# Turned probabilities: one PSUM copy by Scalar, masks by Vector and GpSimd from SBUF

## What was changed

The turned probabilities are no longer read from PSUM by the two masks. ACT copies the bank (128 x 512 floats) into a new SBUF buffer `turned`, at the head of its slot, before the other items of the slot and before the exponentials. DVE makes own_T from `turned` and POOL makes prev_T from it. `turned` is one buffer: the copy of unit U waits for both masks of unit U-1. PE turns unit U when unit U-1 has been copied (before: masked), and its products with V wait for both masks. On POOL the masks lie between the normalisations, and the rounding rest of w_h behind the last of them.

```diff
+    turned, _ = put("turned", [P, GH, P], x_at)
...
 @block.gpsimd
+            def prev_of(U):
+                gp.wait_ge(turned_out, U + 1)
+                gp.wait_ge(pv_done, CREDIT + U - 1)
+                nc.gpsimd.tensor_tensor(by_query(U, prev_T[U % 2]), by_query(U, turned), for_query(U, prev_mask),
+                                        ALU.mult).then_inc(prev_masked, 1)
-            for U in range(UNITS):
+            for U in range(UNITS + LAG_T):
+                if U >= LAG_T:
+                    prev_of(U - LAG_T)
+                if U >= UNITS:
+                    continue
                 gp.wait_ge(inv_ready, U + 1)
                 nc.gpsimd.tensor_tensor(probs[U % 4][:, :, :], probs[U % 4][:, :, :],
...
 @block.scalar
             for s, row in enumerate(rows):
+                if 0 <= s - LAG_T < UNITS:
+                    U = s - LAG_T
+                    act.wait_ge(turn_done, CREDIT + U + 1)
+                    act.wait_ge(own_masked, U)
+                    act.wait_ge(prev_masked, U)
+                    nc.scalar.activation(turned[:, :, :], turn_bank, ACT.Copy).then_inc(turned_out, 1)
                 for item in row:
                     if item.kind == "oT" or item.kind in SOON:
                         emit(item)
...
 @block.vector
             def mask(U):
-                dve.wait_ge(turn_done, CREDIT + U + 1)
+                dve.wait_ge(turned_out, U + 1)
                 dve.wait_ge(pv_done, CREDIT + U - 1)
...
-                nc.vector.tensor_tensor(of_rows(own_T[U % 2][:, :, :]), of_rows(turn_bank), allowed(own_mask), ALU.mult)
-                nc.vector.tensor_tensor(of_rows(prev_T[U % 2][:, :, :]), of_rows(turn_bank), allowed(prev_mask), ALU.mult)\
-                    .then_inc(masked, 1)
+                nc.vector.tensor_tensor(by_query(U, own_T[U % 2]), by_query(U, turned), for_query(U, own_mask), ALU.mult)\
+                    .then_inc(own_masked, 1)
...
 @block.tensor
             def turn_probs(U):
                 pe.wait_ge(norm_done, U + 1)
-                pe.wait_ge(masked, 1 + U)
+                pe.wait_ge(turned_out, U)
...
             def probs_v(U):
-                pe.wait_ge(masked, 1 + U + 1)
+                pe.wait_ge(own_masked, U + 1)
+                pe.wait_ge(prev_masked, U + 1)
```

More of the change, by code:

```diff
@@ L295, in block_kernel @@
         turn_done = sem("turn_done")
-        masked = sem("masked")
+        turned_out = sem("turned_out")
+        own_masked = sem("own_masked")
+        prev_masked = sem("prev_masked")
         pv_done = sem("pv_done")
@@ L390, in block_of, with by_query, for_query @@
             return UNIT_LIST[U][0]
+        def by_query(U, t):
+            return t[:, :, :].rearrange("p r (g q) -> p (r g) q", q=WARM) if block_of(U) == 0 else t[:, :, :]
+        def for_query(U, mask):
+            return mask[:, P - WARM:P].unsqueeze(1).to_broadcast([P, GH * DC, WARM]) if block_of(U) == 0 else \
+                mask[:, :].unsqueeze(1).to_broadcast([P, GH, P])
         def units_through(j):
@@ L871, in then @@
                 dve.wait_ge(setup_dve, step[0])
-            dve.sem_inc(masked, 1)
             dve.sem_inc(o_ready, 1)
```

## The program it belongs to

```python
def reference(x, cond, w_cond, w_qkv, w_out, Wx, Wh, b, W1, b1, W2, b2):    # x: (2, 2048, 512) f32
    x = x + attn(cond_mod(x, cond), w_qkv, w_out)
    x = x + ffn(rnn(x, cond, Wx, Wh, b), W1, b1, W2, b2)

def attn(x, w_qkv, w_out):        # 16 heads of 32, blocks of 128 queries, keys of this and the previous block
    base = (tj >= ti + 1) & (tj <= ti + 128)      # ti: query 0..127, tj: key 0..255 (previous block, own block)
    scores = einsum("bhnqd,bhnkd->bhnqk", qb, k_kv) / sqrt(32)
    attn = softmax(where(band_mask, scores, -1e30))
    return einsum("bhnqk,bhnkd->bhnqd", attn, v_kv) @ w_out

def rnn(x, ...):                  # h_t = tanh(x_t Wx + b + h_{t-1} Wh), a scan over the tokens
def ffn(h, ...):                  # relu(h W1 + b1) W2 + b2
```

## Baseline

| | |
|---|---|
| median of 3 runs | 386.75 us (386.57 to 400.3) |
| profiled execution, its own time | 386.68 us |
| span of its slowest core (core 2) | 384.9 us |
| spans of the 8 cores | 382.4 to 384.9 us |
| busy over the span: PE, PEld, DVE, ACT, POOL | 94%, 84%, 64%, 45%, 12% |

### One profiled run, no edit

The page is one execution under the profiler, slowest core; times in us unless marked ns, Lnnn a source line. Parts: engine busy times, 40 slices in busy tenths (PEclk is TensorE's granted clock), DMA queues, the critical chain, the costliest instruction groups (busy, mean ns, idle before and its releaser), DMA issues.

```text
span 384.9 us, 7107 instructions; the slowest of 8 cores (382.4 to 384.9 us)
## 1 busy us (share of the span) xinstructions
PE 363.5 (94%) x2710; PEld 322.4 (84%) x2710; DVE 248.1 (64%) x749; ACT 173.1 (45%) x592; POOL 45.5 (12%) x56
## 2 busy tenths in 40 slices
PE   1999989999999889999999999999999999999992
PEld 1699868797778669999999999999998888888871
DVE  0776687766888623888888888888878732333221
ACT  1655556244445425555455545554555333233210
POOL 2800182112222600000000000000000500000000
PEclk9999999999999998999999999999999999999998
DMA  6985000000029600940000000000001000000003
GB/s 174 317 177 133 3 1 2 0 2 2 2 44 301 205 2 2 273 166 1 2 0 3 2 0 3 2 0 3 0 2 24 6 0 2 0 0 3 0 4 112
DMA packets 11385, 18.97 MB, mean 49 GB/s; under 512 B 3952, under 2 KB 3952, under 8 KB 10832
## 3 DMA queue, kind: packets, MB, share of 16 engines
q1 hardware_dynamic: 10464, 17.66, 15.7%
q10 hardware_dynamic: 800, 0.53, 0.5%
q0 software_dynamic: 80, 0.26, 0.3%
HBM read 17.40 MB, written 1.05 MB: 48 GB/s over the span
## 4 chain that ended last, share of the span: by engine, by line
PE 83%; DVE 7%; ACT 3%; issue 3%; DMA 2%; ACTq 0%; DVEq 0%
PE ps L1452 26%; PE ps L1247 12%; PE ps L1248 11%; PE ps L1249 11%; PE ps L1457 8%; PE ps L1384 2%; ACT probs L761 2%; DMA x_nat<-xseq 2%; PE ps L1413 2%; PE ps L1440 1%; DVE row_max L979 1%; DVE ps L978 1%; PE ps L1326 1%; PE ps L1322 1%; DVE prev_T L1005 1%
## 5 line engine op out<-in xcount | busy, mean ns | idle before, releaser
L1452 PE MATMUL ps<-states,w_h_hi 128*128 128x228 f32 (+2 forms) x576 | 133.1, 329 | 0.0
L1457 PE MATMUL ps<-states,w_h_lo 128*128 128x114 f32 (+2 forms) x541 | 120.2, 223 | 0.0
L1452 PEld LDWEIGHTS ps<-states,w_h_hi 128*128 128x128 f32 x576 | 107.4, 191 | 4.8 <-DVE states L1054 0.5
L1457 PEld LDWEIGHTS ps<-states,w_h_lo 128*128 128x128 f32 x541 | 103.8, 192 | 0.0
L782 ACT ACTIVATE states<-pre 128x114 fp32r<-128x114 f32 (+2 forms) x144 | 42.4, 295 | 62.9 <-DVE pre L1047 60.4
L1041 DVE TENSOR_TENSOR pre<-ps,xp 128x114 f32<-128x114 f32 (+2 forms) x144 | 48.0, 354 | 10.9 <-PE ps L1457 10.9
L1054 DVE TENSOR_TENSOR states<-pre,states 128x114 fp32r<-128x114 f32 (+2 forms) x148 | 40.4, 273 | 14.5 <-ACT pre L785 10.4
L803 ACT ACTIVATE hid_tmp<-ps,b_T 128x206 f32<-128x206 f32 x32 | 16.9, 634 | 54.0 <-PE ps L1249 54.0
L785 ACT ACTIVATE pre<-pre 128x114 f32<-128x114 f32 (+2 forms) x144 | 40.6, 282 | 0.0
L761 ACT ACTIVATE probs<-ps,neg_max 128x128 f32<-128x128 f32 x68 | 24.0, 365 | 34.8 <-DVE neg_max L980 29.9
L1047 DVE TENSOR_TENSOR pre<-pre,ps 128x114 f32<-128x114 f32 (+2 forms) x144 | 38.6, 268 | 1.2
(11 more groups left out here) (207 smaller groups left out, 708.5 us busy)
## 6 DMA issues: line engine op xcount, KB each, us to landing
w_raw<-w SPq DMA_DIRECT2D x8, 1024.0 KB, 13.8
stage_probs<-w_cond SPq DMA_DIRECT2D x4, 256.0 KB, 8.0
stage_own<-w_qkv SPq DMA_DIRECT2D x1, 1024.0 KB, 10.0
stage_q<-w_qkv SPq DMA_DIRECT2D x1, 1024.0 KB, 12.7
stage_v<-w_qkv SPq DMA_DIRECT2D x1, 1024.0 KB, 15.3
stage_probs<-w_out SPq DMA_DIRECT2D x8, 128.0 KB, 4.1
stage_own<-w_x SPq DMA_DIRECT2D x1, 1024.0 KB, 8.4
w_h_raw<-w_h SPq DMA_DIRECT2D x1, 1024.0 KB, 6.5
```

The lines of the kernel that those rows point to most:

```text
L1452: nc.tensor.matmul(sums[m][:, :, cols], w_h_hi[:, k, m * P:(m + 1) * P], state(s, k, slice(0, 2), cols), start=(taken[m] == 0 and not lo_w ...
L1457: last = nc.tensor.matmul(sums[m][:, 0, cols], w_h_lo_sb[:, k, m * P:(m + 1) * P], state(s, k, 0, cols), start=False, stop=(taken[m] == DC))
```

## A guess before measuring

The prediction took PE to bound the attention. It summed 386.75 + 1.5 (later products with V) + 0.5 (lesser slips) - 1.0 (waits removed by the earlier turn) = 387.8 us, range 385.2 to 391.0.

## Measured

The kernel now needs 6.1% more time.

The changed kernel takes 410.84 us (median of 4 runs, 410.18 to 417.89), where the kernel before took 386.75. The ratio is 1.0614, 95% interval 1.0589 to 1.0640: 6.1% slower, about 24 us. The profiled execution took 410.18 us, and the spans of its cores are 405.0 to 408.4 us.

What follows compares the result with a forecast made beforehand.

Steps and rivals of the forecast that it cites:

- POOL has room for 17 more such operations: On POOL in the attention: it can take one added mask per unit, each about 1.04 us.
- The duration: POOL's new mask prev_T: about 1.04 us, as POOL's normalisation of the same shape takes.
- The loop that I did name: ACT and DVE order: exponentials 1.50, copy 0.61, mask 0.68, copy_predicated and maximum about 1.6; 4.4 us a slot, mostly hidden.
- 1.0 us net for the whole change: Whole kernel: 1.5 us later products with V, plus 0.5 lesser slips, minus 1.0.
- the mask from SBUF: DVE's own_T after the copy: 0.68 us, the same as from PSUM before.
- TensorE does bound this stage: Attention: PE is busy 9.07 to 10.0 of every 10 us while the masks run.
- Vector's freed time: DVE, 0.7 us a unit: if the loop stays hidden, removes most of PE's idle time, giving about 385 us.
- TensorE's earlier turn: PE turns the next unit some 0.7 us sooner, removing one or two waits of about 0.5 us.

## Looking back

### Why the prediction was wrong

**The main cause is GpSimd's order of work.** I forecast 387.8 us, hardly a change, and 410.84 were measured. In the changed kernel GpSimd's mask prev_T stands behind a normalisation that waits for a reciprocal, which Vector makes behind its own mask and the maximum of the same slot. Everything behind prev_T waits for it: the next copy, and the products with V with the scores behind them. That closes a loop of 5.85 us in the slot from 100.7 to 106.6 us (copy 0.63, own_T and the wait for the scores 1.06, copy_predicated 0.73, maximum 0.73, negation 0.08, reciprocal 0.25, normalisation 0.99, prev_T 1.38, each from start to start), where a slot had taken 4.47 us on average before and took 5.9 in the changed kernel. The loop through the products with V and the scores is as long (5.84 us from prev_T to prev_T), and Vector's copy_predicated waited 7.0 us in all for the scores. So with a second buffer for the copy, which frees only the copy from prev_T, nothing came back (410.7 us at best). TensorE's waits at the products with V came to about 20 us, 14.8 of them put down to prev_T; before, its longest wait for a mask was 0.5 us. With nothing changed but these two operations of GpSimd exchanged, so that the mask comes first, the kernel took 393.35 us: 17.5 of the 24 us were this order.

**The step that failed: "POOL has room for 17 more such operations".** That was read from the busy share (2 of 10 us), and room is not enough. The 15 normalisations from 61 us on had 53.6 us of idle time before them, all put down to Vector's reciprocal: these rows said that GpSimd sat blocked in each slot until late in Vector's work. An operation placed behind such a wait inherits it. The duration was sized nearly right (1.26 us against 1.04). The start was wrong by 3.8 us: in that slot it began at 105.20 us, where its input was ready at 101.4.

**The loop that I did name was real, but only a small part.** I forecast exponentials, copy, own_T, copy_predicated and maximum at 4.4 us a slot. With GpSimd's mask first the masks were 4.29 us apart from 122 to 131 us, where those of the same units were 3.6 and 2.8 apart before. I allowed 1.0 us net for the whole change, and with GpSimd's mask first the excess was 6.6 us, 2.5 of them the blocking told below. When Vector took own_T from the PSUM bank again and the copy fed only GpSimd, 3.7 us came back (389.68 us), so beyond the blocking the chain of Vector through Scalar is worth about 1 us. With both masks on Vector behind the copy, and so GpSimd's order out of it, the kernel took 400.01 us, 3.3% above before. How much of that is the copy's place isn't shown: TensorE's mean clock was also lower there (0.93 from 60 to 110 us and 0.91 from 110 to 165, against 1.00 and 0.97 before), and one mask stood blocked for 4.0 us.

**A term that was missing: Vector and GpSimd block each other.** I let the mask from SBUF cost the 0.68 us that it had cost from PSUM. Alone it does (0.69), but when prev_T had started first it took up to 1.77 us, and prev_T 1.80 instead of 1.26 when it came second. Keeping the two apart with one more wait took the kernel from 393.35 to 390.84 us. In the kernel as changed the late prev_T mostly missed own_T (mean 725 ns; only the last three prev_T took 1.8 us), so blocking is a small part of its 24 us: the order hid it. The Trainium skill, SBUF — State Buffer, section "Who interferes with whom", says that "A DVE instruction with two SBUF inputs contends with a GpSimd instruction that reads SBUF", and that whichever holds the shared ports keeps them for its whole instruction. The runs agree: own_T beside an operation of 4.57 us took 4.68 us, and beside the same operation the mask with one input in PSUM took 0.68 us in the kernel before.

**The clock made it worse.** TensorE had full clock in nearly all of the attention before. After a wait of 3.5 us for prev_T at 116 to 119 us the granted clock was 0.50, the lower of its two levels (1.2 of 2.4 GHz), from 120 to 126 us, and once more from 140 to 146 us. A row of TensorE's timeline and one of the windows of that kernel:

```profile
119.19 0.61 PE L1432 MATMUL ps<-prev_T,v_nat 128*32 128x128 f32 x8 [3.52 <-POOL prev_T L635]
```

```profile
120.00:122.00 2.00, 2.00 (x18) 1.62 (x14) 0.52 (x2) 0.60 (x1) 0.00 (x0) 0.50 0.00 0
```

In these stretches the 128x512 products came 0.43 us apart instead of 0.23. By the granted clock (0.88 on average from 110 to 165 us) that is at most some 7 us of work lost, a part of the 24, not beside it: it went away as well when GpSimd's mask came first (1.00 from 80 to 150 us; one window of ten, 70 to 80 us, stood at 0.83). How much of it was hidden in waits was not measured.

**What was right:** before the change TensorE does bound this stage (busy 9.5 to 10 us of every ten from 90 to 140 us), and no kernel tried here was faster than it, so Vector's freed time bought nothing that a time shows. What TensorE's earlier turn is worth alone, counted at up to 1.0 us, was not measured; nothing of it shows in a time.

What stays open is the last 0.7% with own_T from the bank. The trace of that kernel shows TensorE waiting 3.8 us for GpSimd's later mask, and Vector's negated maximum at 424 instead of 170 ns; neither was removed by itself.

### What to carry to other kernels

Before work is given to an engine that looks idle, read what its idle time waits for and where in its order the new work will stand: behind a late wait it starts late, however empty the engine is. Then write down the whole loop from one slot to the next, through every engine's program order, and compare it with the slot, not only the busy shares. When a ring of waits is slow, opening one edge (here a second buffer) may give nothing, because another loop of the same length can run through the same instruction. Then it is that instruction's place to change.

### What the hardware showed that I had not expected

- A Vector product with both inputs in SBUF and a GpSimd product on SBUF exclude each other to the end: in the cases seen, 0.69 us became 1.76 beside one of 1.29 us and 4.68 beside one of 4.57 us, each time ending 0.55 us behind GpSimd. The other way round 1.26 us became 1.80.
- The tiny negation of the maximum (128x4, SBUF to SBUF, one input) took 0.63 to 0.71 us instead of 0.17 in the seven of 14 slots in which GpSimd's mask ran beside it.
- A GpSimd product of 128x512 took 1.04 us in place with a factor spread from 128x4, and 1.26 us into another buffer with a 128x128 mask spread over four heads.
